# Two softmax attentions of a chained kernel: compact scores, another split of the steps over the engines, later weight folds

### Which function is being tuned?

```python
def _mha(x, Wqkv, bqkv, Wo, bo):          # x: S=16, B=256, D=128; H=4, hd=32
    S, B, _ = x.shape
    qkv = x @ Wqkv.T + bqkv
    q, k, v = jnp.split(qkv, 3, axis=-1)
    to_heads = lambda t: t.reshape(S, B, H, hd).transpose(1, 2, 0, 3)
    q, k, v = (to_heads(q), to_heads(k), to_heads(v))
    scores = jnp.einsum('bhqd,bhkd->bhqk', q, k) * (1.0 / np.sqrt(hd))
    att = jax.nn.softmax(scores, axis=-1)
    o = jnp.einsum('bhqk,bhkd->bhqd', att, v)
    o = o.transpose(2, 0, 1, 3).reshape(S, B, D)
    return o @ Wo.T + bo
y = _layer_norm(x + _mha(_layernorm(x), ...), g1, be1)
idx = jnp.argmax(y.reshape(S * B, D) @ Wg.T, axis=-1)     # which of 8 experts a row goes to
z = _layer_norm(y + _moe(y, Wg, W1, b1, W2, b2), g2, be2)
```

### What was edited?

In both attentions the scores are kept compact: 16 per query row and head in place of 32. `k_x` holds four copies of the keys, each zero outside its head's 32 partitions, laid out by head and row; `q_x` holds two copies of the queries, zero outside one column `b`; the scores of 32 rows are two accumulating products of 64 columns in place of one of 128. ScalarE copies the keys of heads 0 and 1, VectorE those of heads 2 and 3 in one product with a mask. The mask addition is gone. The softmax runs on 16 scores; the product with 1/sum spreads them to 32, one transpose of 128 partitions writes `p_c`, and four DMAs of 32 KB from the sync queue set its blocks into `p_t`. The mean and variance of the norms come from `bn_aggr` on VectorE and not from sums on GpSimd; the second normalisation is done by ScalarE straight into the payload. The order of the steps on each engine is new, each body is written out with no loop, VectorE has 14 stages in place of 8 and TensorE 9. The payload has five buffers in place of three. All twelve folds of the third block are made after the experts of the first attention; the guard rows of `sorted_dram` are written by two early DMAs. The code that is left out holds the same steps at other places, the semaphores and the tiles' declarations.

```diff
-        k_x, p_t = parts(early, (3, 2, 4, HM, 32), (3, 2, HM, P))
+        k_x, p_t = parts(early, (3, HM, 2 * P), (3, 4, 2 * HM, 32))
+        _, q_x, p_c, s16, v_m = parts(late, (2 * P,), (3, 2, 2 * P), (3, 2 * P), (3, 2 * HM, 16), (6, 2, P))
+        zt_m, zg_t = zt[:, :, :, :].rearrange("p c n t -> p (c n) t"), z0[:, :, :, :].rearrange("p c n t -> p c (n t)")
...
+                def body(i, s, has, lap):
+                    c = i % 3
+                    if i == 0:
+                        sp.wait_ge(p_cleared, 2 * n + 2)
+                    sp.wait_ge(g["p_c"], o + i + 1)
+                    after(sp, g["att"], o + i - 2)
+                    for q in range(4):
+                        rows_q = slice(32 * q, 32 * q + 32)
+                        sp.dma_start(p_t[rows_q, c, q, :, :], p_c[rows_q, c, :].rearrange("p (g k) -> p g k", k=32))\
+                            .then_inc(p_in[c], 16)
+                pipeline(sp, PAIRS, 1, 1, body, PAIRS)
+
...
-                        for t in range(2):
-                            for q in range(4):
-                                last = nc.tensor.matmul(SB[32 * q:32 * q + 32, t * P:(t + 1) * P],
-                                                        q_t[:, c2, t * P + 32 * q:t * P + 32 * q + 32],
-                                                        k_x[:, c2, t, q, :, :].rearrange("p h k -> p (h k)"),
-                                                        start=True, stop=True)
...
+                        pe.wait_ge(g["q"], o + p + 1)
+                        pe.wait_ge(g["k"], o + p + 1)
+                        pe.wait_ge(g["kd"], o + p + 1)
+                        after(pe, g["centred"], o + p)
                         for t in range(2):
+                            for two in range(2):
+                                for q in range(4):
+                                    at = t * P + 32 * q
+                                    last = nc.tensor.matmul(SB[32 * q:32 * q + 32, t * 64:(t + 1) * 64],
+                                                            q_x[:, c, two, at:at + 32],
+                                                            k_x[:, c, :, at + 16 * two:at + 16 * two + 16],
+                                                            start=(two == 0), stop=(two == 1))
+                        last.then_inc(g["s"], 1)
...
+                    if has(4):
+                        p, c = i - 4, (i - 4) % 3
+                        pe.wait_ge(p_in[c], uses(p, 3, 64))
+                        pe.wait_ge(g["v"], o + p + 1)
+                        after(pe, g["att_t"], o + p)
                         for t in range(2):
                             for h in range(HM):
                                 last = nc.tensor.matmul(AV[DM * h:DM * (h + 1), t * P:(t + 1) * P],
-                                                        v_r[:, c3, t, DM * h:DM * (h + 1)], p_t[:, c3, t, h, :],
+                                                        v_m[:, p % 6, t, DM * h:DM * (h + 1)], p_t[:, c, :, t * HM + h, :],
...
+                        for two in range(2):
+                            mine = slice(16 * two, 16 * two + 16)
+                            last = nc.scalar.activation(q_x[:, c, two, :].rearrange("p (n k) -> p n k", k=32)[:, :, mine],
+                                                        QV[:, 0:256].rearrange("p (n k) -> p n k", k=32)[:, :, mine],
+                                                        ACT.Copy, scale=DM ** -0.5)
+                        last.then_inc(g["q"], 1)
...
+                        act.wait_ge(g["shift"], ob + p + 10)
...
+                        for t in range(2):
+                            last = nc.scalar.activation(pay[:, c, t, 0:D], tmp[:, c3, t, :], ACT.Identity,
+                                                        bias=shift[:, c3, 2 + t:3 + t], scale=rstd[:, c3, 2 + t:3 + t])
+                        last.then_inc(g["z1"], 1)
...
+                        for h in range(2):
+                            rows_h = slice(DM * h, DM * (h + 1))
+                            last = nc.scalar.activation(k_x[rows_h, c, h, :], KB[rows_h, 0:256], ACT.Copy)
+                        last.then_inc(g["k"], 1)
...
+                        nc.vector.tensor_tensor(inv2[:, c, :, :], inv[:, c, :].unsqueeze(2).to_broadcast([P, 2 * HM, 2]),
+                                                pmask[:, :].unsqueeze(1).to_broadcast([P, 2 * HM, 2]),
+                                                ALU.mult).then_inc(g["sum"], 1)
...
+                        nc.vector.tensor_reduce(out=mx[:, p % 3, :], in_=scores, axis=AX.X, op=ALU.max).then_inc(g["max"], 1)
+                        nc.vector.tensor_tensor(p_x[:, c, :, :, :],
+                                                s16[:, c, :, :].unsqueeze(2).to_broadcast([P, 2 * HM, 2, 16]),
+                                                inv2[:, c, :, :].unsqueeze(3).to_broadcast([P, 2 * HM, 2, 16]),
+                                                ALU.mult).then_inc(g["prob"], 1)
...
+                        for k in (2, 3):
+                            last = nc.vector.bn_aggr(mvs[:, c, k, :], stats[:, c, k, :])
+                        last.then_inc(g["agg1"], 1)
...
+                        nc.vector.tensor_tensor(s16[:, c, :, :], scores, mx[:, c, :].unsqueeze(2).to_broadcast([P, 2 * HM, 16]),
+                                                ALU.subtract).then_inc(g["centred"], 1)
+                        nc.vector.transpose(p_c[:, c, :], p_x[:, c, :, :, :].rearrange("p g a k -> p (g a k)")).then_inc(g["p_c"], 1)
...
+                        nc.vector.tensor_tensor(k_x[2 * DM:, c, 2:4, :], KB[2 * DM:, 0:256].unsqueeze(1).to_broadcast([2 * DM, 2, 256]),
+                                                k_mask[2 * DM:, :].unsqueeze(2).to_broadcast([2 * DM, 2, 256]),
+                                                ALU.mult).then_inc(g["kd"], 1)
...
-                        for q in range(4):
-                            rows = slice(32 * q, 32 * q + 32)
-                            last = nc.vector.transpose(
-                                p_t[rows, c3, :, :, 32 * q:32 * q + 32].rearrange("p t h k -> p (t h) k"),
-                                sc[rows, c3, :, :, :].rearrange("p t h k -> p (t h) k"))
-                        last.then_inc(g["p_t"], 1)
...
-                        nc.vector.tensor_tensor(raw, SB[:, 0:256].rearrange("p (n k) -> p n k", k=32),
-                                                far[:, :].unsqueeze(1).to_broadcast([P, 2 * HM, 32]),
-                                                ALU.add).then_inc(g["masked"], 1)
...
-                pipeline(dve, PAIRS, DEPTH, 3, body, FIRST)
+                pipeline(dve, PAIRS, 14, 1, body, PAIRS)
...
+                        nc.gpsimd.tensor_tensor(var_m[:, c, w], mvs[:, c, w, 1], eps4[:, w], ALU.add)
+                        nc.gpsimd.tensor_tensor(nmean[:, c, w], mvs[:, c, w, 0], minus4[:, w], ALU.mult).then_inc(g["step"], 1)
+                        pool.wait_ge(g["step"], ob + i + 1)
+                        nc.gpsimd.tensor_tensor(rstd[:, c, w], var_m[:, c, w], half_neg[:, w], ALU.pow).then_inc(g["rstd"], 1)
                         pool.wait_ge(g["rstd"], ob + i + 1)
+                        nc.gpsimd.tensor_tensor(shift[:, c, w], nmean[:, c, w], rstd[:, c, w], ALU.mult).then_inc(g["shift"], 1)
...
-            sp.wait_ge(m_s["att"], PAIRS)
+            sp.wait_ge(m_s["s"], PAIRS)
             for m, w in enumerate(("Wq", "Wk", "Wv")):
                 sp.dma_start(wb_raw[:, m, :], b[w]).then_inc(wb_in, 16)
+
+        table(0)
+
+        experts(0, x2_dram[:, :])
+
 
         @on("tensor")
         def _(pe):
             pe.wait_ge(wb_in, 16 * 3)
-            pe.wait_ge(r_step, 1)
-            hat_products(pe, hats_b1, N_F)
-        table(0)
+            hat_products(pe, hats_b, N_F)
+
+        @on("scalar")
+        def _(act):
+            hat_copies(act, hats_b, N_F)
 
         @on("vector")
         def _(dve):
-            hat_copies(dve, hats_b1, N_F, of_vector=True)
-        experts(0, x2_dram[:, :])
-
-
-        @on("tensor")
-        def _(pe):
-            hat_products(pe, hats_b2, N_F + len(hats_b1))
-
-        @on("scalar")
-        def _(act):
-            hat_copies(act, hats_b2, N_F + len(hats_b1))
+            hat_copies(dve, hats_b, N_F, of_vector=True)
         x3_done = block_b()
         attention_block(1, x3_dram, x3_done)
         table(1)
```

More of the change, by code:

```diff
@@ new lines, in body @@
+                    if has(7):
+                        p = i - 7
+                        pe.wait_ge(g["zt1"], o + p + 1)
+                        after(pe, g["gate_read"], o + p)
+                        for t in range(2):
+                            last = nc.tensor.matmul(GB[:, t * E:(t + 1) * E], zg_t[:, p % 3, t * P:(t + 1) * P], wg[:, :],
+                                                    start=True, stop=True)
+                        last.then_inc(g["gate"], 1)
+                    if has(5):
```

(70 more changed lines are left out.)

428 lines of the change are left out of this document (218 added, 210 removed).

### Where does the old version spend its time?

The page is one execution under the profiler, slowest core; times in us unless marked ns, Lnnn a source line. Parts: engine busy times, 40 slices in busy tenths (PEclk is TensorE's granted clock), DMA queues, the critical chain, the costliest instruction groups (busy, mean ns, idle before and its releaser), DMA issues.

```text
span 806.0 us, 18935 instructions
## 1 busy us (share of the span) xinstructions
PE 664.6 (82%) x5406; PEld 566.1 (70%) x5406; DVE 553.9 (69%) x1986; ACT 335.1 (42%) x837; POOL 475.2 (59%) x1101
## 2 busy tenths in 40 slices
PE   5889999968688865799993999994778876499994
PEld 3678888844566655799992888883566665399894
DVE  2688888755699985588882344433589996477885
ACT  2323323215577731355542222221577761155551
POOL 5446646645478886077785333323258887356776
PEclk9899999998999975999996999997699996599998
DMA  7900000031231113233314000004001111222230
GB/s 212 311 24 14 15 18 13 20 83 41 45 90 39 39 44 141 60 83 88 84 47 116 15 20 20 20 20 117 1 2 40 46 47 41 85 71 77 75 78 23
DMA packets 53287, 48.92 MB, mean 61 GB/s; under 512 B 5840, under 2 KB 47740, under 8 KB 53104
## 3 DMA queue, kind: packets, MB, share of 16 engines
q1 hardware_dynamic: 45978, 34.55, 15.9%
q0 software_dynamic: 5568, 12.97, 4.5%
q10 hardware_dynamic: 1686, 0.73, 0.3%
HBM read 28.97 MB, written 19.83 MB: 61 GB/s over the span
## 4 chain that ended last, share of the span: by engine, by line
PE 34%; DVE 33%; issue 10%; POOL 8%; ACT 6%; DMA 4%; DVEq 3%; ACTq 1%; POOLq 1%; SPq 0%
PE wide L1412 4%; DVE early L1033 4%; PE wide L1385 4%; PE bank L1398 4%; DVE early L734 3%; PE bank L1254 3%; DVE hid_f L1306 3%; POOL rstd L532 2%; DVE stats L509 2%; PE wide L454 2%; DVEq L1299 2%; DVE stats L1302 2%; DVE z L536 2%; ACT z L978 2%; DVE late L1328 1%
## 5 line engine op out<-in xcount | busy, mean ns | idle before, releaser
L518 POOL TENSOR_TENSOR both_m<-stats 128x2 f32<-128x2 f32 (+1 forms) x94 | 19.1, 204 | 176.3 <-DVE stats L509 175.8
L1211 POOL TENSOR_TENSOR rstd<-var_e,half_neg 128x1 f32<-128x1 f32 x78 | 57.4, 736 | 72.5 <-DVE var_e L1316 69.0
L1254 PE MATMUL bank<-zt,late 128*128 128x128 f32 x624 | 91.4, 288 | 4.8 <-ACT late L1287 2.2
L532 POOL TENSOR_TENSOR rstd<-spread_m,half_neg 128x2 f32<-128x2 f32 (+1 forms) x94 | 86.0, 915 | 7.4
L1254 PEld LDWEIGHTS bank<-zt,late 128*128 128x128 f32 x624 | 78.4, 195 | 13.3 <-issue 6.4
L1120 POOL DMA_INDIRECT sorted_dram<-rows_e,pos x64 | 66.4, 1038 | 15.5 <-issue 15.1
L1287 ACT ACTIVATE late<-we 128x512 f32 x78 | 49.2, 631 | 30.9 <-PE bank L1254 25.0
L1033 DVE STREAM_TRANSPOSE early<-sc 32x256 f32<-32x256 f32 x128 | 55.8, 436 | 1.5
L1265 PE MATMUL wide<-late,hid_f 128*128 128x128 f32 x416 | 55.2, 276 | 0.9 <-DVE tmp L1312 0.8
L1265 PEld LDWEIGHTS wide<-late,hid_f 128*128 128x128 f32 x416 | 50.6, 192 | 1.4 <-issue 1.1
L963 ACT ACTIVATE early<-bank 32x256 f32<-32x256 f32 x128 | 47.4, 371 | 1.1
(11 more groups left out here) (259 smaller groups left out, 1936.6 us busy)
## 6 DMA issues: line engine op xcount, KB each, us to landing
rows_e<-sorted_dram SPq DMA_DIRECT2D x78, 128.5 KB
xa<-x_dram SPq DMA_DIRECT2D x9, 640.0 KB, 6.6
we<-L_ffn_W SPq DMA_DIRECT2D x16, 256.0 KB
x_dram<-xout SPq DMA_DIRECT2D x32, 128.0 KB, 1.8
sorted_dram<-hid_f SPq DMA_DIRECT2D x16, 128.5 KB, 3.2
rows_e<-L_ffn_b SPq DMA_DIRECT2D x1, 2048.0 KB
xa<-L_attn_a_x SPq DMA_DIRECT2D x3, 512.0 KB, 6.2
sorted_dram<-rows_e,pos POOLq DMA_INDIRECT x64, 2.8
```

Of the source, the lines that this page charges most:

```text
L532: nc.gpsimd.tensor_tensor(rstd[:, slot, w], spread_m[:, slot, 0, w], half_neg[:, w], ALU.pow).then_inc(rstd_made, 1)
L1211: nc.gpsimd.tensor_tensor(rstd[:, s % 3, 0:1], var_e[:, s % 3, :], half_neg[:, 0:1], ALU.pow).then_inc(g["rstd"], 1)
L1254: last = nc.tensor.matmul(to[:, (m % 2) * P:(m % 2 + 1) * P], we_t[:, c1, m * P:(m + 1) * P], zt[:, c1, 0, 0:P], start=True, stop=True)
```

### How fast was the old version?

| | before |
|---|---|
| time, median of 3 runs | 805.21 us (804.89 to 805.32) |
| profiled execution: time | 807.94 us |
| profiled execution: span of its trace | 806.0 us |
| busy: PE (TensorE) | 664.6 us, 82% |
| busy: DVE (VectorE) | 553.9 us, 69% |
| busy: POOL (GpSimd) | 475.2 us, 59% |
| busy: ACT (ScalarE) | 335.1 us, 42% |
| chain that ended last, by engine | PE 34%, DVE 33%, issue 10%, POOL 8%, ACT 6%, DMA 4% |
| first attention | about 180 to 315 us of the span |
| second attention | about 555 to 690 us of the span |

### Did it help?

Faster: a run takes 4.0% less time than it did.

| | before | after |
|---|---|---|
| time, median | 805.27 us (804.89 to 805.68) | 772.22 us (771.5 to 774.63) |
| ratio after / before | | 0.9599, 95% interval 0.9577 to 0.962 |
| profiled execution: time, span | 807.94, 806.0 us | 772.52, 770.2 us |
| busy: PE | 664.6 us, 82% | 668.3 us, 87% |
| busy: DVE | 553.9 us, 69% | 509.4 us, 66% |

The change made the kernel 33 us faster; 782 us was predicted. The two spans differ by 35.8 us. From TensorE's first record of an attention to the start of its last store, the first takes 121.4 in place of 136.3 us and the second 115.7 in place of 133.3: together 32.5 of the 35.8 us. After the first attention, the stretch from the last store to the first expert product became 3.7 us shorter, and the stretch from there to the first product of the third block 3.6 us longer.

The account below looks back on a forecast made before the run. VectorE was taken to bound the attentions before and TensorE after. From 805 us it took 15 for the pace, 4 for filling and draining and 4 for the folds: 782 us, range 767 to 798.

Parts of the forecast that it names:

- VectorE sets the pace at 6.4 us per pair.: Both attentions: VectorE, busy 19.61 of 20 us, bounds the old kernel; the change cuts its work to 5.0 to 5.3 us.
- TensorE becomes the bound, 5.8 us busy and 5.9 with waits, 15 us over 2 x 15 steps.: Both attentions: TensorE bounds after the change, a pair goes from 6.4 to 5.9 us, saving 15 us.
- The added 0.5 us for 32 narrow score products: TensorE's scores: 32 records of half the columns hardly get shorter than 16 wide ones, adding 0.5 us per pair.
- The pace was taken to be even.: Both attentions: one step from 6.4 to 5.9 us per pair was applied to all 15 steps of each.
- Filling and draining give 2 us each per attention.: Start and end of the attentions: independent steps between dependent ones save another 2 us each, 4 in all.
- The folds give 4 us.: Third block's folds, moved behind the first experts: 6 us saved ahead of them, 2 paid back, net 4.

### Why the prediction came near, and where it was wrong

The direction was right. The size fell short: 23 us of gain were forecast and 33 measured. The reason given, VectorE's work, was one of three.

The measured cause: before the change three things each held a pair of the two attentions at 6.0 us or more. VectorE was busy 19.6 of 20 us in the full stretch; GpSimd's own program took 6.5 us; and each body was a round trip between TensorE and ScalarE, 6.0 to 6.3 us at full clock in a kernel where VectorE and GpSimd were both relieved. The change acts on all three at once: less on VectorE, nine small GpSimd operations down to four, and an order in which steps of other pairs lie between dependent ones. TensorE then runs back to back, and a full pair takes 5.08 us. That lasts until the first indirect store. From there on the pairs lie 6.4 us apart in the second attention and 6.1 in the first. The score products of pairs 0 to 7 of the second attention went from 44.8 to 27.1 us apart; those of pairs 7 to 15 stayed at 51.5. The two attentions gave 32.5 of the 35.8 us between the spans.

That relief of VectorE and GpSimd was not enough is what the runs on the kernel before showed: with 1.3 us of VectorE per pair taken out it took 811.7 us, 0.7 to 1.2% slower; with GpSimd's statistics relieved too, 799.7 us, 5.5 us faster by the ratio (both leave out the attention of three quarters of the rows; the rest runs). That the rest needed the new order is by exclusion: no run changed the order alone. It is plainest in the second attention ahead of the first store, where at full clock the relieved kernel in the old order took 6.0 to 6.3 us per pair and the change 2.9 to 5.1.

Step by step:

- **"VectorE sets the pace at 6.4 us per pair."** It was one of three limits, and relief of it alone gave nothing. By the Trainium skill, "Perfetto Trace Analysis", section "Identifying the Most-Contended Engine", the engine of highest occupancy is to be optimised first; here VectorE was that engine in the full stretch, and the runs go another way, as a kernel with less VectorE work was slower. A busy share of 98% shows that an engine is full, not that the next limit is far away. This step failed, and with it the reading of the engines behind it: ScalarE and TensorE were weighed, and GpSimd was put at nothing, though it was busy 16.9 of 20 us and its timeline had no wait for anybody in 6.5 us. The opening of the attention, where VectorE was half idle and the pairs were already 6.4 us apart, was the other sign, though part of it stood at half clock.
- **"TensorE becomes the bound, 5.8 us busy and 5.9 with waits, 15 us over 2 x 15 steps."** TensorE does become the bound, at 5.08 us. The added 0.5 us for 32 narrow score products in place of 16 wide records was mis-sized: they took 0.58 us in all, where the wide ones took 0.59. The 5.3 us of busy time per pair taken from the old kernel was too much also, as it counts instructions in flight that overlap; the distance between two starts is what adds up. The Trainium skill, "TensorE: Matmul & The Clock Gate", section "Part 3: Packing small matmuls — row/col tiling", has products at different positions of the array run at once. The trace agrees: a record of 64 columns lasts about 220 ns, and the next starts 18 ns behind it on average; at 128 columns it is 279 and 37 ns. VectorE, forecast at 5.0 to 5.3 us per pair, was busy 4.5 in full bodies of 5.08 us.
- **The pace was taken to be even.** It is not. With the stores issued only after the scores, every full pair took 5.08 us and the scores of the second attention were 67.5 us apart from first to last. With the stores between, TensorE's semaphore increments reach VectorE and ScalarE late in nearly every body that has stores, and each waits about 1.8 us (30.7 and 30.9 us of such waits over the kernel); the same scores take 78.6 us. That is 11.1 us in the second attention and 8.4 in the first, and no term of the prediction held it. So the gain per pair was larger than forecast at first and nothing or little later. The two misses cancel only in part: 15 us were forecast for the pace in both attentions together, and 16.2 and 17.7 us, 34 in all, came between the first and the last scores of the two. That the forecast came near the time is in part luck: a bound set too high stood against a cost that was left out.
- **"Filling and draining give 2 us each per attention."** The forecast was 4 us in all. The drain gave nothing: from the last scores to the last store 31.9 us before in both attentions, 33.0 and 32.4 after. The gain is in the filling, where the seven first steps gave 13.5 and 17.7 us.
- **"The folds give 4 us."** About right. Moved alone they gave 3.6 us (2.0 to 5.3). In the trace of the change the stretch ahead of the experts is 3.7 us shorter, and the one from there to the third block 3.6 us longer, so that inside the change less of it may be left.

Part of the opening's gain may be clock. In 564 to 576 us of the second attention the old kernel's granted clock was 0.50, that is 1.2 GHz, while TensorE paused twice in each body for ScalarE; the new one has 0.88 from 545 to 552 us and 1.00 after. The first 256-column product of a body stood 1.01 us ahead of the next at half clock and 0.53 at full, and TensorE's share of the round trip there was 2.76 us per body; an estimate from these is some 1.4 us for each of two or three bodies, about 4 us at most. Little of it may be real: the old kernel's next pairs, from 583 to 602 us at full clock, lay 6.3 to 6.5 us apart too.

What stays open is why the increments come late. The four DMAs that set the probabilities in place are not it: without them the kernel took 769.0 us, and the waits were there. The stores are necessary: with them out of the way no increment was late. Whether it is their packets or their issuing on GpSimd, no run separated. They are not enough: the old kernel issued the same stores, and none of its increments in the attentions was late; but with the old order and both VectorE and GpSimd relieved, 48 of them were (ScalarE waited 1.6 us at 611 us). What the delay costs depends on who waits. With 1.3 us per pair given back to VectorE as transposes that nobody reads, the kernel took 767.1 us, 5 us less than the change (ratios to the kernel before 0.9497 and 0.9599): ScalarE's copy of the attention output met the delay (at most 1.4 us) in place of the row maximum and the copy of the second norm (up to 2.7 us). In its second attention pairs with stores lay 5.6 us apart in place of 6.4, with VectorE the full engine, and the opening was 3.2 us longer. That shift is in the traces; that it is the cause of the difference is read from them, and no run varied it by itself.

### What carries over to other kernels?

Before you name one engine as the bound, look at a stretch where that engine is not full: if the pace is the same there, a second limit may lie beside the first, and relieving one may give nothing. Look at the granted clock of that stretch too; here it was 0.50, and only a kernel with the full engines relieved showed the round trip at full clock. Go through every engine: GpSimd, 16.9 of 20 us busy and without a wait of its own, was one of the three limits here. Measure the distance between two starts of the same product over the whole stage, pair by pair, since a stage's mean hides a fast part and a slow part. Where a stage has scattered stores, compare the pace ahead of the first with the pace behind it; here that showed 5.08 and 6.4 us.

### What did the runs show of the hardware?

- While the packets of an indirect store of 128 rows moved (DMA engines 91% busy in 587.4 to 587.9 us), TensorE executed one record in half a microsecond at full clock, and VectorE and ScalarE none. The increments of three groups of products arrived together 1.5 to 1.8 us after the second store of the body had started, 1.8 to 2.7 us behind their products.
- Adding 1.3 us per pair of VectorE work that nobody reads made the kernel faster (767.1 against 772.2 us; ratios to before 0.9497 and 0.9599).
- With VectorE work taken away, small GpSimd operations were stretched: a 128x4 product took 0.79 us in place of 0.20, and GpSimd's program of one body went from 6.50 to 7.27 us. What VectorE ran at those moments was not varied, so the cause is open.
- 32 records of products with 64 columns took 0.58 us, 16 with 128 columns 0.59 us.
